# The last tile of a DLRM tower gathered and computed in two halves

### What does this kernel compute?

```python
e = jnp.stack([tbl_0[ids[:, 0]], tbl_1[ids[:, 1]], ..., tbl_25[ids[:, 25]]], axis=1)
combined = jnp.concatenate([dense_features[:, None, :], e], axis=1)      # 512 x 27 x 128
interactions = jnp.einsum('bnd,bmd->bnm', combined, combined)
z = jnp.concatenate([dense_features, interactions[:, _TRIU_I, _TRIU_J]], axis=1)
h = jnp.concatenate([z, r_dense_features], axis=1)                       # 607 wide
h = jnp.maximum(h @ W_top1 + b_top1, 0.0)                                # 607 x 512
h = jnp.maximum(h @ W_top2 + b_top2, 0.0)                                # 512 x 256
y = h @ W_top3                                                           # 256 x 1
```

### Which lines change?

The first three tiles are gathered as before, with the 18 fields in five groups instead of six that also held the dense vector. For the last tile the tables of two fields are joined, and one gather fetches the rows of 64 samples for both fields; nine such gathers make the first half and nine the second. The transposes, copies, products of pairs and layers of the last tile go by halves. The dense features are loaded transposed; one copy puts them into `vecs`. They are also loaded into rows of `pair_dots` that hold no product, so that the first layer's matmuls over pairs take them in; the two blocks of dense weights are laid into the rows of `w_pair` and `w_again` and summed there. The order of work in the engines' programs changes with it, in the stage of the found fields as well (that part of the diff is left out here).

```diff
-GROUPS = [(7, 8, 9, 10), (3, 4, 5), (0, 1), (19, 20, 21, 22), (13, 14, 15, 16), (11, 24)]
-GATHERED = [v - 1 for group in GROUPS for v in group if v]
+GROUPS = [(1, 4, 7, 10), (3, 9, 15, 21), (5, 8, 11, 14), (13, 16, 19), (20, 22, 24)]
+GATHERED = [v - 1 for group in GROUPS for v in group]
 assert sorted(FOUND + GATHERED) == list(range(FIELDS))
 
+LAST_GROUPS = [(8, 9, 10, 11, 13, 14, 15, 16), (1, 3, 5, 7), (19, 20, 21, 22), (4, 24)]
+PAIRED = [(group[i] - 1, group[i + 1] - 1) for group in LAST_GROUPS for i in range(0, len(group), 2)]
+assert sorted(f for pair in PAIRED for f in pair) == sorted(GATHERED)
+
+UNITS = [(0, 0, P), (1, 0, P), (2, 0, P), (3, 0, P // 2), (3, P // 2, P)]
...
+def last_turn(h, n):
+
+    return turn(3, 0) + h * len(LAST_GROUPS) + n
...
+def spare_rows():
+    rows = [(row, j) for j in range(RUN) for row in range(Q * NQ) if j >= quadrant_slots(row // Q)]
+    rows += [(row, j) for j in range(RUN) for row in range(Q * NQ) if j < quadrant_slots(row // Q) and row % Q >= N]
+    return rows[:P]
...
+            sp.dma_start(pair_dots[:, :, :, :], dense_rows).then_inc(dense_rows_loaded, 16)
+            sp.dma_start(w_pair[:, :, :], pair_weights).then_inc(w_pair_loaded, 16)
+            sp.dma_start(w_again[:, :, :], dense_weights).then_inc(w_pair_loaded, 16)
+            sp.dma_start(paired_ids_sb[:, :, :], paired_ids).then_inc(paired_ids_loaded, 16)
+            sp.dma_start(paired_starts_sb[:, :, :], paired_starts).then_inc(paired_ids_loaded, 16)
...
-            for t in range(tiles):
+            for t in range(tiles - 1):
                 for n, f in enumerate(GATHERED):
                     if t:
 
@@ -228,6 +252,16 @@
                         out=rows[:, t, n, :], out_offset=None, in_=tables[f],
                         in_offset=bass.IndirectOffsetOnAxis(ap=ids_sb[:, t, f:f + 1], axis=0),
                     ).then_inc(gathered[f], 16)
+            pool.wait_ge(paired_at_made, 1)
+            for h in range(2):
+                for n in range(len(PAIRED)):
+                    if h:
+
+                        pool.wait_ge(paired_gathered[n], 16)
+                    pool.indirect_dma_start(
+                        out=paired_rows[:, h, n, :], out_offset=None, in_=paired_tables[n],
+                        in_offset=bass.IndirectOffsetOnAxis(ap=paired_at[:, h, n:n + 1], axis=0),
+                    ).then_inc(paired_gathered[n], 16)
...
-            if vs[0] == 0:
-                copy(dense_t[:, t, :], src[:, 0, :])
             copy(vecs[:, t, :, vs[0]:vs[-1] + 1:vs[1] - vs[0]].rearrange("d p n -> d n p"), src).then_inc(placed[i % 2], 1)
 
+        def place_last(eng, copy, h, n):
+
+            vs = LAST_GROUPS[n]
+            i = last_turn(h, n)
+            eng.wait_ge(transposed, i + 1)
+            half_p = P // 2
+            src = turned[i % 2][:, 0:len(vs) * half_p]
+            dst = vecs[:, tiles - 1, h * half_p:(h + 1) * half_p, :]
+            if len(vs) == 8:
+                for k in range(2):
+                    run = vs[4 * k:4 * k + 4]
+                    last = copy(dst[:, :, run[0]:run[0] + 4].rearrange("d p n -> d n p"),
+                                src[:, k * 4 * half_p:(k + 1) * 4 * half_p].rearrange("d (n p) -> d n p", n=4))
+            else:
+                last = copy(dst[:, :, vs[0]:vs[-1] + 1:vs[1] - vs[0]].rearrange("d p n -> d n p"),
+                            src.rearrange("d (n p) -> d n p", n=len(vs)))
+            last.then_inc(placed[i % 2], 1)
...
-            def sum_weights():
-
-                dve.wait_ge(w1_dense_loaded, 32)
-                dve.tensor_tensor(w_dense[:, :], w_dense[:, :], w_again[:, :], ALU.add).then_inc(weights_summed, 1)
+            def sum_weights(j):
+
+                dve.wait_ge(w_pair_loaded, 32)
+                dve.tensor_tensor(w_pair[:, j, :], w_pair[:, j, :], w_again[:, j, :], ALU.add).then_inc(weights_summed, 1)
+
+            def find_paired():
+
+                dve.wait_ge(paired_ids_loaded, 32)
+                dve.tensor_tensor(paired_at[:, :, :], paired_ids_sb[:, :, :], paired_starts_sb[:, :, :], ALU.add
+                                  ).then_inc(paired_at_made, 1)
...
-            sum_weights()
+            find_paired()
+            sum_weights(0)
+            sum_weights(1)
+            sum_weights(2)
+            sum_weights(3)
+            place(dve, dve.tensor_copy, 2, 0)
             lay_over(0, 0, 0)
             lay_over(0, 0, 1)
             lay_over(0, 0, 2)
+            lay_over(0, 1, 0)
             lay_over(0, 0, 3)
-            lay_over(0, 1, 0)
             lay_over(0, 1, 1)
-            place(dve, dve.tensor_copy, 2, 0)
             lay_over(0, 1, 2)
+            lay_over(0, 1, 3)
             lay_over(1, 0, 0)
-            lay_over(0, 1, 3)
-            place(dve, dve.tensor_copy, 2, 2)
             lay_over(1, 0, 1)
             lay_over(1, 0, 2)
+            place(dve, dve.tensor_copy, 2, 2)
             lay_over(1, 0, 3)
             lay_over(1, 1, 0)
             lay_over(1, 1, 1)
             lay_over(1, 1, 2)
+            first_layer(0)
+            lay_over(1, 1, 3)
             place(dve, dve.tensor_copy, 2, 4)
-            lay_over(1, 1, 3)
-            first_layer(0)
             lay_over(2, 0, 0)
             lay_over(2, 0, 1)
-            place(dve, dve.tensor_copy, 3, 0)
             lay_over(2, 0, 2)
+            first_layer(1)
+            place_last(dve, dve.tensor_copy, 0, 1)
+            lay_over(2, 0, 3)
             lay_over(2, 1, 0)
-            lay_over(2, 0, 3)
+            keep(0)
+            place_last(dve, dve.tensor_copy, 0, 3)
             lay_over(2, 1, 1)
             lay_over(2, 1, 2)
-            place(dve, dve.tensor_copy, 3, 2)
             lay_over(2, 1, 3)
-            first_layer(1)
-            keep(0)
-            first_layer(2)
-            place(dve, dve.tensor_copy, 3, 4)
-            keep(1)
             lay_over(3, 0, 0)
             lay_over(3, 0, 1)
             lay_over(3, 0, 2)
             lay_over(3, 0, 3)
+            place_last(dve, dve.tensor_copy, 1, 1)
+            keep(1)
+            first_layer(2)
+            place_last(dve, dve.tensor_copy, 1, 3)
+            first_layer(3)
+            keep(2)
             lay_over(3, 1, 0)
             lay_over(3, 1, 1)
             lay_over(3, 1, 2)
             lay_over(3, 1, 3)
-            keep(2)
-            first_layer(3)
             keep(3)
+            first_layer(4)
+            keep(4)
...
+            def place_dense():
+
+                act.wait_ge(dense_loaded, 16)
+                copy(vecs[:, :, :, 0].rearrange("d t p -> d (t p)"), dense_sb[:, :]).then_inc(dense_placed, 1)
...
+            place_dense()
+            place_picked(0)
             place(act, copy, 0, 0)
...
+            place(act, copy, 2, 1)
             lay_under(1, 0, 0)
-            place(act, copy, 2, 1)
             lay_under(1, 0, 1)
             lay_under(1, 0, 2)
             lay_under(1, 0, 3)
+            first_layer(0)
             lay_under(1, 1, 0)
-            place(act, copy, 2, 3)
             lay_under(1, 1, 1)
             lay_under(1, 1, 2)
+            place(act, copy, 2, 3)
             lay_under(1, 1, 3)
-            first_layer(0)
-            place(act, copy, 2, 5)
+            second_layer(0, 0)
+            second_layer(0, 1)
+            first_layer(1)
             lay_under(2, 0, 0)
             lay_under(2, 0, 1)
             lay_under(2, 0, 2)
+            place_last(act, copy, 0, 0)
             lay_under(2, 0, 3)
             lay_under(2, 1, 0)
             lay_under(2, 1, 1)
+            place_last(act, copy, 0, 2)
             lay_under(2, 1, 2)
-            place(act, copy, 3, 1)
             lay_under(2, 1, 3)
-            first_layer(1)
-            second_layer(0, 0)
-            second_layer(0, 1)
-            place(act, copy, 3, 3)
-            first_layer(2)
-            second_layer(1, 0)
-            second_layer(1, 1)
-            place(act, copy, 3, 5)
             lay_under(3, 0, 0)
             lay_under(3, 0, 1)
             lay_under(3, 0, 2)
+            second_layer(1, 0)
             lay_under(3, 0, 3)
+            second_layer(1, 1)
+            first_layer(2)
+            place_last(act, copy, 1, 0)
+            first_layer(3)
+            place_last(act, copy, 1, 2)
+            second_layer(2, 0)
+            second_layer(2, 1)
             lay_under(3, 1, 0)
             lay_under(3, 1, 1)
             lay_under(3, 1, 2)
             lay_under(3, 1, 3)
-            second_layer(2, 0)
-            second_layer(2, 1)
-            first_layer(3)
             second_layer(3, 0)
             second_layer(3, 1)
+            first_layer(4)
+            second_layer(4, 0)
+            second_layer(4, 1)
...
+            def transposes_last(h, n):
+                i = last_turn(h, n)
+                pe.wait_ge(placed[i % 2], i // 2)
+                before = sum(len(vs) for vs in LAST_GROUPS[:n]) // 2
+                for k in range(len(LAST_GROUPS[n]) // 2):
```

(178 more changed lines are left out.)

183 lines of the change are left out of this document (90 added, 93 removed).

### Where does the old version spend its time?

The page is one execution under the profiler, slowest core; times in us unless marked ns, Lnnn a source line. Parts: engine busy times, 40 slices in busy tenths (PEclk is TensorE's granted clock), DMA queues, the critical chain, the costliest instruction groups (busy, mean ns, idle before and its releaser), DMA issues.

```text
span 123.8 us, 3827 instructions
## 1 busy us (share of the span) xinstructions
PE 102.6 (83%) x1554; PEld 72.1 (58%) x1559; DVE 76.8 (62%) x250; ACT 60.6 (49%) x174; POOL 74.9 (60%) x79
## 2 busy tenths in 40 slices
PE   4994889899999999999486697666996998374993
PEld 4641444445445545457364597556994997362990
DVE  4586994959696969200689978544966042597011
ACT  4100644254617443435989888268281513895021
POOL 2877888788877788877787878787878600000000
PEclk9999999999999999999959689998599999997699
DMA  2999999992111111012121212121212100000000
GB/s 67 229 350 390 387 383 380 351 263 67 42 42 50 42 53 53 21 45 60 49 72 48 70 44 64 48 68 49 62 44 62 44 26 0 5 5 0 0 3 1
DMA packets 6947, 12.49 MB, mean 101 GB/s; under 512 B 2833, under 2 KB 3857, under 8 KB 6930
## 3 DMA queue, kind: packets, MB, share of 16 engines
q1 hardware_dynamic: 4626, 7.53, 18.3%
q0 software_dynamic: 2304, 4.72, 12.7%
HBM read 12.25 MB, written 0.00 MB: 99 GB/s over the span
## 4 chain that ended last, share of the span: by engine, by line
PE 55%; ACT 11%; issue 9%; POOL 9%; DMA 7%; DVE 6%; DVEq 0%
PE acc L671 11%; POOL rows L227 9%; PE gram L645 9%; PE top L611 8%; PE top L604 8%; ACT pair_dots L472 7%; PE top L597 7%; DMA rows<-in_tbl_dram,ids_sb 5%; PE turned L628 5%; DVE pair_dots L303 4%; ACT vecs L472 3%; PE acc L660 3%; PE top L685 2%; PE top L692 2%; DMA ids_sb<-in_ids_dram 2%
## 5 line engine op out<-in xcount | busy, mean ns | idle before, releaser
L227 POOL DMA_INDIRECT rows<-in_tbl_dram,ids_sb x72 | 74.1, 1029 | 23.0 <-issue 21.6
L303 DVE COPY_PREDICATED pair_dots<-over,gram 32x64 f32<-32x64 int32 (+2 forms) x128 | 27.0, 211 | 17.4 <-ACT pair_dots L472 15.5
L472 ACT ACTIVATE vecs<-turned 128x512 f32<-128x512 f32 (+2 forms) x18 | 17.4, 966 | 33.4 <-PE turned L628 33.4
L472 ACT ACTIVATE pair_dots<-gram 32x64 f32<-32x64 f32 (+1 forms) x128 | 26.6, 208 | 8.0 <-PE gram L645 5.5
L273 DVE TENSOR_SCALAR onehot<-wanted,row 128x512 bf16<-128x512 int16 x64 | 20.0, 357 | 9.3 <-PE top L611 5.9
L645 PE MATMUL gram<-vecs 128*27 128x27 f32 x1024 | 14.0, 201 | 10.1 <-issue 5.7
L645 PEld LDWEIGHTS gram<-vecs 128*27 128x27 f32 x1024 | 11.9, 112 | 13.0 <-issue 9.6
L671 PE MATMUL acc<-pair_dots,w_pair 128*128 128x128 f32 (+1 forms) x128 | 17.9, 305 | 0.0
L671 PEld LDWEIGHTS acc<-pair_dots,w_pair 128*128 128x128 f32 (+1 forms) x128 | 17.6, 222 | 0.4 <-DVE pair_dots L303 0.4
L597 PE MATMUL top<-onehot,table 128*128 128x512 bf16 x63 | 16.4, 401 | 0.2 <-DVE onehot L273 0.2
L628 PE MATMUL turned<-ident,rows 128*128 128x128 f32 x72 | 14.0, 296 | 2.7 <-DMA rows<-in_tbl_dram,ids_sb 2.2
(11 more groups left out here) (33 smaller groups left out, 50.0 us busy)
## 6 DMA issues: line engine op xcount, KB each, us to landing
table<-chunks SPq DMA_DIRECT2D x7, 512.0 KB, 10.9
rows<-in_tbl_dram,ids_sb POOLq DMA_INDIRECT x72, 2.5
w_pair<-pair_weights SPq DMA_DIRECT2D x4, 256.0 KB
wanted<-ids_by_field SPq DMA_DIRECT2D x1, 896.0 KB, 7.3
table<-chunks SPq DMA_DIRECT2D x4, 128.0 KB, 2.5
w_sb<-in_W_top_dram SPq DMA_DIRECT2D x1, 512.0 KB
dense_sb<-in_r_dense_features_dram SPq DMA_DIRECT2D x1, 256.0 KB, 9.0
w_dense<-in_W_top_dram SPq DMA_DIRECT2D x1, 256.0 KB, 12.4
```

The costliest lines, as they stand in the source:

```text
L227: pool.indirect_dma_start(out=rows[:, t, n, :], out_offset=None, in_=tables[f], in_offset=bass.IndirectOffsetOnAxis(ap=ids_sb[:, t, f:f + ...
L303: last = dve.copy_predicated(dot_cells(t, h, q, g, j, w - j), rows_over.to_broadcast([Q, w - j, HALF]), gram_cells(h, q, RUN * g + j - 1, ...
L472: return act.activation(dst, src, ACT.Copy)
```

### How long did it take before?

| | before |
|---|---|
| median of 3 runs | 125.44 us (124.29 to 127.02) |
| the profiled execution | 125.62 us |
| span in the profile | 123.8 us |
| TensorE (PE) busy | 102.6 us, 83% |
| TensorE weight loads (PEld) busy | 72.1 us, 58% |
| VectorE (DVE) busy | 76.8 us, 62% |
| ScalarE (ACT) busy | 60.6 us, 49% |
| GpSimd (POOL) busy | 74.9 us, 60% |
| DMA packets | 6947, 12.49 MB |
| mean granted TensorE clock | 0.944 |

### Did it help?

The edit cost 4.4% of the run time.

The changed kernel takes 130.26 us (median of 4 runs, 129.9 to 131.2), the kernel before 125.82 us beside it: 1.044 times as long, with a 95% interval of 1.032 to 1.057. It is slower, where 119 us were forecast. The changed kernel was timed only here; the kernel before, timed again beside the later kernels, had medians of 124.72 to 126.24 us, so a difference of 1 us to the changed kernel says little.

What follows compares the result with a forecast made beforehand. The prediction took the gathers to bound the second half, the last landing plus its tail setting the end: 102.5 + 4.0 + 3.8 + 3.2 + 4.3 = 117.8 us of span, plus 1.8 gives 119.6, slightly less: 119 us, range 115.5 to 123.

Steps and rivals of the forecast that it cites:

- the opening one: Second half of the kernel: bound by 72 GpSimd gathers; the last landing, about 101.2 us, plus work hanging on it sets the end.
- the backlog: TensorE's queue ahead of the last tile's last transposes: predicted 0.5 us less than in the kernel before.
- first-layer products ahead of the last pair products: TensorE's queue in the tail, ahead of the copies: predicted to add 0.6 us.
- the price of half a unit: Tail over 64 columns instead of 128: 32 products about 3.2 instead of 5.1 us, layers behind about 4.3 instead of 4.75.
- last transposes at 102.5: First term of the span's sum: 102.5 us, the last tile's last transposes, after a last landing near 101 us.
- 4.0 us to the first copy: Second term, from last transposes to first copy out of the product banks: 4.0 us, against 103.05 to 106.43 before.
- 3.8 us of copies up to the products: Third term, copies behind the last pair products: four blocks take 3.8 us, where eight took 7.5 us.
- 3.2 us of products: Fourth term, last 32 first-layer products: about 3.2 us over 64 columns instead of 5.1 us over 128.
- 4.3 us to the end: Fifth term, the layers behind the last first-layer products: about 4.3 us instead of 4.75 us.
- The way to the other side: VectorE and ScalarE finish the last tile's first half after 101 us, delaying the second: 127 us; chance of slower 0.05.
- The larger loads and weight sums: About 1.5 MB more loads and three more weight sums: predicted to lie off the path.
- Halving gathers and copies: Last tile: first half complete at about 90 us, processed during the second's fetch; only 64 samples left after the last landing.

### Why was the prediction wrong?

Forecast were 119 us; measured were 130.26 us, 1.044 times the kernel before. The main cause of the slowdown: the layers of the last tile were split into two units of 64 samples, which cost TensorE as much as two whole tiles, and the second of them ran at 1.2 GHz to its end. Sixteen first-layer matmuls over 64 columns took 1.90 to 2.00 us, those over 128 columns 1.95 us. The last 32 took 7.06 us at half clock, where the kernel before took 5.07 us. From the start of these products to the end of the span the kernel before needed 123.8 - 113.98 = 9.8 us, the changed one 128.2 - 115.07 = 13.1 us. That is 3.3 of the 4.4 us that the spans differ by; the other 1.1 us is their later start, in spite of half the copies ahead of them. With the last tile's layers done once over 128 columns the kernel took 126.73 us, 3.5 us less.

The step that failed first is the opening one: that the gathers bind the second half, and that the last landing plus the work behind it gives the time. Without the changed kernel's last nine gathers it took 130.97 us, no less than with them; without the 18 gathers of its last tile the kernel before took 124.53 us beside 124.72. The landing near 101 us (100.3 by the trace; the time to landing counts from the start of the issue, and the prediction added the issue's 0.9 us to it) and the transposes at 103.05 us looked like cause and effect, but the queue would have come to those transposes then anyway. What binds is the chain of pair products (those of `grams`, the 27 vectors of each sample with themselves), copies and layers through three engines that keep a fixed order, at a clock that fell in the wait ahead of the last first-layer products in both kernels, and in some of the earlier waits.

The second is the backlog, the work ahead of the last transposes in TensorE's queue, which the sum had 0.5 us smaller. It grew: the last gather landed at 99.3 us, and TensorE came to its transposes at 107.17 us. It had been busy all of 100 to 110 us, with the first-layer products of the third tile and of the first half, and with a second layer, all ahead in the program. For first-layer products ahead of the last pair products the prediction counted 0.6 us; those of the first half alone took 2.00 and 1.90 us.

The third is the price of half a unit: 3.2 us for products that took 7.06, and 4.3 us for the layers and the rest, which took 6.1. With the last unit computed over all 128 columns, so with more arithmetic, the kernel took 127.98 us, 2.3 us less, and the clock came back while these products ran. With ten spare matmuls (their result is not used) in TensorE's waits in the tail it took 125.02 us, and the same products over 64 columns took 3.68 us at full clock. So even there they cost what 128 columns cost (3.74 us in the kernel before, at 72 us).

Term by term the span was forecast as 117.8 us: last transposes at 102.5 (107.17 measured), 4.0 us to the first copy (3.3), 3.8 us of copies up to the products (4.6), 3.2 us of products (7.1), 4.3 us to the end (6.1). The copies were priced about rightly; 4.7 us of the miss are the backlog, 5.7 us the tail at low clock and the columns that saved nothing.

The way to the other side that the prediction named, the first half of the last tile not being done by 101 us, with 127 us, came nearest. It named VectorE and ScalarE; they were busy for 7.5 and 7.3 of the 10 us from 90 us on, and TensorE's queue was the late one. Moving the one copy that TensorE waited 1.94 us for gave nothing that can be measured (130.77 us).

The larger loads and weight sums, which the prediction put off the path, show no loss together with the new order around them (pair products begin at 57.37 instead of 56.99 us). Halving gathers and copies, from which the prediction took its gain, is not shown to gain anything: with layers whole and much the same order the kernel took 126.94 us with the last tile gathered whole and 126.73 us by halves, though in the changed kernel the copies behind the last pair products took 4.6 us in place of 7.5. With halves, whole layers and another order of work, in which the last tile's transposes and pair products stand ahead of first-layer products, it took 124.89 us, and with 22 spare matmuls in the waits as well 120.99 us, 0.974 of the kernel before (0.959 to 0.989). The same means does not help every program: 14 of these in the kernel before made it slower, 127.42 us (1.022 of it, 1.012 to 1.032).

The pauses in the pair products for which the profile shows no reason do not carry the loss: they sum to 2.1 us in the profiled execution of the changed kernel and to 5.7 us in that of the kernel before. What stays open: how the measured loss parts into the added unit and the low clock, since each remedy alone gives back most of it; and the dense part by itself, which was only run with an order of the first 25 us that did not suit it (129.17 us).

### What carries over to other kernels?

That a transfer lands just ahead of its use does not make it the bound: take the transfer away in thought, and ask when the queue of the using engine would have come to that instruction; a run without the transfer settles it. Before splitting a stage by its moving columns, look in the trace at what a matmul of half the columns costs; here it cost the same, so a split added a unit of work. A wait in a tail is paid twice when TensorE's clock falls in it, and the products behind it have to be priced at the level that the profile shows there. Two variants that differ in two things at once, as halves and order did here, price neither.

### What did the runs show of the hardware?

The profile shows two records for each f32 matmul of the program (16 for the eight of `pair_products`). One with a 128-column weight takes 0.11 to 0.12 us in a dense run at 2.4 GHz, whether 64 or 128 columns move (in the changed kernel's chain of waits 16 records over 64 columns in 1.73 and 1.93 us, 16 over 128 in 1.79). The Trainium skill, "TensorE: Matmul & The Clock Gate", section "LDWEIGHTS (loading the stationary operand)", says that loading weights goes by the number of weight columns, 107 ns for 128 as an estimate from its formula; the trace agrees with that as the floor.

In the tail the granted clock was at 0.50 when the last first-layer products ran, after a wait of 2.5 us ahead of them in the kernel before and of 1.1 us in the changed one. Over 128 columns it came back while they ran, in the kernel whose last unit runs over 128 columns (0.50 from 116 to 118 us, 0.74 up to 120, 1.00 after that) and in the kernel before (stretches: length, busy us of PE, PEld, DVE, ACT, POOL, then clock, DMA share, GB/s):

```profile
114.00:116.00 2.00, 2.00 (x10) 2.00 (x11) 0.38 (x1) 0.00 (x0) 0.00 (x0) 0.50 0.00 0
116.00:118.00 2.00, 2.00 (x17) 2.00 (x17) 0.00 (x0) 0.35 (x2) 0.00 (x0) 0.83 0.00 0
```

Over 64 columns it stayed at 0.50 to the end and the products took 7.06 us, in three kernels: the changed one, the one without its last nine gathers, and the one with the third layer moved. Held at 1.00 by spare products ahead, it stayed there through the same 64-column products to their end, 6 us later. The Trainium skill, same page, Part 1, says that throttling is the default and activity releases it; in the changed kernel TensorE's row was full at 0.50 from 116 to 124 us and the clock did not rise.

Runs of 27-column pair products pause for 0.5 to 2.7 us with nothing waited for. In the kernel before, 16 GB/s move in the microsecond ahead of one such pause, 16 KB, when no gather runs any more; its page counts twelve packets of the kind "instruction" on one queue, 0.20 MB in sum:

```profile
105.00:106.00 1.00, 1.00 (x141) 1.00 (x130) 0.00 (x0) 0.43 (x3) 0.00 (x0) 1.00 0.06 16
...
107.00:108.00 1.00, 0.00 (x0) 0.00 (x0) 0.92 (x5) 0.93 (x6) 0.00 (x0) 1.00 0.00 0
```

```profile
q8 instruction: 12, 0.20, 0.6%
```

The packet records of the traces show when each of these packets ran. From 56 us on, the traces of all 17 kernels have 49 such pauses of more than 0.4 us. Each has one of these packets beside it, and TensorE goes on 1.2 to 1.6 us after the packet has ended, whether the pause is 0.5 or 2.7 us long. In the kernel before the packets end at 59.8, 83.2 and 106.8 us, and TensorE goes on at 61.1, 84.6 and 108.2. So the pauses are waits for code, by their timing in every trace; other such packets fall into runs of larger matmuls and stop nothing (85.9 and 99.6 us in the kernel before). The 14 spare products in the kernel before put two of these packets instead of one into the third tile's pair products, and with them the second pause there. The Trainium skill, "Runtime: NRT & Kernel Launch", section "Instruction fetch mechanics", says that an engine's code comes in blocks of 16 KiB over its own DMA queue, mostly hidden; the traces agree on the size, and in these runs of small products it is not hidden.
